# A pre-norm attention and feed-forward layer on eight cores: more token tiles in flight, groups copied out by ScalarE, all sums of the softmax on VectorE, norm units moved, half of the output projection inside the last pair of heads

**Profiler page.** How to read it: one execution, slowest core, us unless ns; L and a number is a source line. 1 busy time by engine, 2 the same in 40 slices (tenths; PEclk the granted TensorE clock), 3 DMA queues, 4 the chain that set the end, 5 groups by cost and what they waited for, 6 DMA issues and landing times.

```text
span 3194.7 us, 42393 instructions; the slowest of 8 cores (3188.2 to 3194.7 us)
## 1 busy us (share of the span) xinstructions
PE 2750.7 (86%) x14271; PEld 1115.7 (35%) x14368; DVE 1919.3 (60%) x1721; ACT 1469.3 (46%) x1254; POOL 1341.3 (42%) x775
## 2 busy tenths in 40 slices
PE   4668888888888888888888887549999999999999
PEld 2333333333333333333333332114444444444443
DVE  4446778778778777777777877873323232323233
ACT  4544555555565565565555556622521313131311
POOL 1215667667756766766666766770000000000000
PEclk9879999999999999999999998659999999999999
DMA  6532221121121122122022111540443525151614
GB/s 187 170 111 27 34 39 27 26 39 29 29 34 30 27 34 37 22 34 43 14 38 39 19 27 26 170 165 1 170 172 119 198 87 230 77 221 59 237 66 172
DMA packets 117361, 262.35 MB, mean 82 GB/s; under 512 B 77600, under 2 KB 83488, under 8 KB 93600
## 3 DMA queue, kind: packets, MB, share of 16 engines
q1 hardware_dynamic: 107648, 223.99, 21.4%
q0 software_dynamic: 9504, 35.66, 6.8%
HBM read 264.05 MB, written 20.73 MB: 89 GB/s over the span
## 4 chain that ended last, share of the span: by engine, by line
PE 65%; DVE 14%; issue 11%; ACT 7%; DMA 2%; DVEq 0%; SPq 0%; ACTq 0%; POOL 0%; POOLq 0%
PE PSA L455 22%; PE PSA L640 10%; PE PSA L618 9%; PE PSA L626 9%; DVE acc L910 6%; PE PSA L538 5%; PE PSA L513 4%; PE PSA L587 3%; ACT ptA L721 3%; ACT ptB L721 3%; DVE acc L907 1%; DVE tot L871 1%; DVE vt L819 1%; DVE stat L794 1%; DMA xst<-xb 1%
## 5 line engine op out<-in xcount | busy, mean ns | idle before, releaser
L721 ACT ACTIVATE ptA<-PSA,biasP 128x1536 bf16<-128x1536 f32 (+1 forms) x384 | 537.2, 1399 | 778.1 <-PE PSA L538 739.0
L910 DVE TENSOR_TENSOR acc<-acc,ptA 128x1024 f32<-128x1024 f32 x352 | 497.7, 1414 | 323.6 <-ACT ptA L721 321.3
L347 POOL TENSOR_TENSOR accp<-accp,ptA 128x512 f32<-128x512 f32 x224 | 484.7, 2164 | 488.0 <-ACT ptA L721 487.8
L910 DVE TENSOR_TENSOR acc<-acc,ptB 128x1024 f32<-128x1024 f32 x352 | 609.0, 1730 | 37.9 <-ACT ptB L721 33.1
L721 ACT ACTIVATE ptB<-PSA,biasP 128x1536 bf16<-128x1536 f32 (+1 forms) x384 | 534.2, 1391 | 0.0
L455 PE MATMUL PSA<-lnxT,wvb 128*128 128x512 bf16 x2048 | 471.1, 379 | 47.3 <-DVE vt L819 47.3
L455 PE MATMUL PSA<-lnxT,wkb 128*128 128x512 bf16 x1920 | 450.1, 386 | 63.5 <-DVE kc L808 49.9
L347 POOL TENSOR_TENSOR accp<-accp,ptB 128x512 f32<-128x512 f32 x224 | 463.3, 2068 | 0.6 <-ACT ptB L721 0.6
L538 PE MATMUL PSA<-qc,kc 64*128 64x512 bf16 x1024 | 296.8, 391 | 181.5 <-ACT ptB L721 129.1
L945 DVE SCALAR_TENSOR_TENSOR gub<-PSA,suc,gsil 128x1024 bf16<-128x1024 f32 x44 | 56.5, 1284 | 460.3 <-PE PSA L626 446.0
L513 PE MATMUL PSA<-ptA,vc 128*64 128x512 bf16 x1024 | 306.9, 403 | 4.5 <-ACT ptB L721 4.5
(11 more groups left out here) (96 smaller groups left out, 2771.3 us busy)
## 6 DMA issues: line engine op xcount, KB each, us to landing
wgi<-wg SPq DMA_DIRECT2D x44, 1024.0 KB, 7.5
wui<-wu SPq DMA_DIRECT2D x44, 1024.0 KB, 9.5
wdi<-wd SPq DMA_DIRECT2D x44, 1024.0 KB, 5.4
xst<-xb SPq DMA_DIRECT2D x32, 1024.0 KB, 7.0
wvb<-wv POOLq DMA_DIRECT2D x16, 512.0 KB, 5.3
wqb<-wq POOLq DMA_DIRECT2D x16, 512.0 KB, 6.8
woD<-wo POOLq DMA_DIRECT2D x16, 512.0 KB, 5.4
res<-xb SPq DMA_DIRECT2D x8, 1024.0 KB, 16.2
```

Of the source, the lines that this page charges most:

```text
L347: g.tensor_tensor(out=dst, in0=dst, in1=src, op=ALU.add).then_inc(g_sm, 1)
L721: s.activation(out=pt[V % 2][:, 0:w], in_=PSA[:, bank * 512:bank * 512 + w], func=AF.Exp, bias=biasP[p % 2][:, half:half + 1], scale=1.0). ...
L910: v.tensor_tensor(out=dst, in0=dst, in1=src, op=ALU.add).then_inc(v_sm, 1)
```

**Timings so far.**

| | before |
|---|---|
| median time | 3201.84 us (3200.91 to 3220.34) |
| profiled execution: time, span of its slowest core | 3196.65 us, 3194.7 us |
| busy share of the span, TensorE / VectorE / ScalarE / GpSimd | 86% / 60% / 46% / 42% |
| 0 to 80 us: TensorE busy, granted clock, data moved | 34.37 us, 0.94, 187 GB/s |
| 80 to 160 us: the same | 51.44 us, 0.81, 169 GB/s |
| 160 to 240 us: the same | 50.06 us, 0.74, 111 GB/s |
| 1000 to 1080 us: the same | 69.49 us, 1.00, 34 GB/s |
| 2160 to 2240 us: the same | 79.58 us, 1.00, 1 GB/s |
| 2480 to 3195 us (715 us): the same | 696.47 us, 1.00, 150 GB/s |

**Reference program.**

```python
def attn(x, Wq, bq, Wk, bk, Wv, bv, Wo, bo):      # x: (2, 4096, 2048), d = 32 groups of h = 64
    q, k, v = x @ Wq + bq, x @ Wk + bk, x @ Wv + bv
    to_heads = lambda t: t.reshape(B, S, d, h).transpose(0, 2, 1, 3)
    q, k, v = to_heads(q), to_heads(k), to_heads(v)
    weights = softmax(einsum('bdsh,bdth->bdst', q, k) / sqrt(32))
    feats = einsum('bdst,bdth->bdsh', weights, v).transpose(0, 2, 1, 3).reshape(B, S, F)
    return feats @ Wo + bo

def ffn(x, ...):                                   # hidden size 5632, weights stored as integers
    W = lambda wq, s: (wq - 128.0) * s[:, None]
    return (silu(x @ W(gate).T) * (x @ W(up).T)) @ W(down).T

x = x + attn(layernorm(x), ...)
x = x + ffn(layernorm(x), ...)
```

**Modification.**

- Stage A: four tile buffers for x in place of three, and all 32 tiles normalized on GpSimd (before: 16 on ScalarE, 16 on GpSimd). Copies out and transposing DMAs are issued a few tiles later.
- Main loop: groups in bank 7 are copied out by ScalarE, ahead of the exponentials of the visit, in place of VectorE. A third buffer takes values on their way to the transposing DMA.
- VectorE sums all two or three blocks of a visit; GpSimd sums none.
- The norm units (sums of squares of the next pair's keys and queries, a bound for the exponentials) move to visits (0, 2), (0, 7) and (1, 2) of a pair; their maxima are read at the start of the visit after, and only visits 4 and 9 wait for them.
- The columns of the first half of the output projection are computed in the visits of the last pair, 15 of their 16 terms, 10 matmuls or so a visit, into bank 7; the weights, the gathered features and the residual are loaded from the pair before on. What is left runs after the loop.

```diff
-UNIT_AT = {3: 0, 7: 1, 8: 2}
+UNIT_AT = {(0, 2): 0, (0, 7): 1, (1, 2): 2}
+OUTS = {}
+_o, _m = 0, 0
+for _v in range(NVIS - 24, NVIS):
+    if _o < 16:
+        _m1 = min(15, _m + PIECE[_v % 12])
+        OUTS[_v] = (_o, _m, _m1)
+        _o, _m = (_o + 1, 0) if _m1 == 15 else (_o, _m1)
...
-    acc = alloc("acc", [128, 2 * 1024], F32, at=T + 12288)
-    accp = alloc("accp", [128, 1024], F32, at=T + 20480)
+    acc = alloc("acc", [128, 6 * 512], F32, at=T + 12288)
-    xst = [alloc("xst%d" % i, [128, D], F32, at=T + 8192 * i) for i in range(3)]
+    xst = [alloc("xst%d" % i, [128, D], F32, at=T + 8192 * i) for i in range(4)]
...
     # GpSimd
         for n in range(32):
-            if n % 2:
-                g.wait_ge(s_sc, 3 * n + 3)
...
+            g.wait_ge(s_sc, 3 * n + 3)
+            if n >= 2:
+                g.wait_ge(t_tr, 2 * (n - 1))
+            g.tensor_scalar(out=xn[n % 2][:, :], in0=xst[n % 4][:, :], scalar1=rstd[n % 2][:, :],
+                            scalar2=shft[n % 2][:, :], op0=ALU.mult, op1=ALU.add).then_inc(g_nx, 1)
...
-            if NB[j] == 3:
-                for half, (s_x, pt) in enumerate(((s_xa, ptA), (s_xb, ptB))):
...
-                        g.tensor_tensor(out=dst, in0=dst, in1=src, op=ALU.add).then_inc(g_sm, 1)
...
     # DMA queue of SyncE
+            if p == NP - 2 and h == 1 and j == 5:
+                e.wait_ge(t_pr, MADE[-1])
                 e.wait_ge(d_wc, 16 * 16)
                 e.dma_start(out=wob[0][:, :], in_=woD[0].rearrange("r c x -> r (c x)")).then_inc(d_wo[0], 16)
+            if p == NP - 2 and h == 1 and j == 7:
+                e.wait_ge(d_ft[0], 16 * 15)
+                for q in range(NP - 1):
+                    e.dma_start(out=featsT[:, q * TO:q * TO + 512], in_=featsD[q][:, 0:512]).then_inc(d_fl[0], 16)
+                for i in range(4):
+                    e.dma_start(out=res[:, i * D:(i + 1) * D], in_=xb[i * 128:(i + 1) * 128, :]).then_inc(d_res[i], 16)
...
         e.wait_ge(t_av, NVIS)
-        e.dma_start(out=wob[1][:, :], in_=woD[1].rearrange("r c x -> r (c x)")).then_inc(d_wo[1], 16)
+        for c in (4, 12):
+            e.dma_start(out=wob[1][:, c * TO:(c + 4) * TO], in_=woD[1][:, c // 2:c // 2 + 2, :].rearrange(
+                "r c x -> r (c x)")).then_inc(d_wo[2], 16)
...
     # TensorE
+        def out_part(o, m0, m1):
+            tt, cb = o // 2, o % 2
+            if m0 == 0:
+                if o:
+                    t.wait_ge(v_op, o)
...
+            for fi in range(m0, m1):
+                k = t.matmul(bkf(7), featsT[:, fi * TO + tt * 128:fi * TO + (tt + 1) * 128],
+                             wob[0][:, fi * TO + cb * 512:fi * TO + (cb + 1) * 512],
+                             start=(fi == 0), stop=(fi == NP - 2))
...
-            if UNITS[V]:
+            if j in (4, 9) and UNITS[V]:
                 t.wait_ge(v_n, UNITS[V])
...
                 if m0 == 0:
-                    t.wait_ge(v_pr, r)
+                    t.wait_ge(*copied(RING[r - 1]))
...
+            if V in OUTS:
+                out_part(*OUTS[V])
...
     # ScalarE
+        def out_of(r):
...
+            s.activation(out=dst, in_=bkf(7), func=AF.Identity, bias=bias[:, p:p + 1],
+                         scale=scale).then_inc(s_pr, 1)
...
+            r = ends(V - 1)
+            if r is not None:
+                out_of(r)
             if V >= 2:
                 s.wait_ge(t_av, V - 1)
                 s.wait_ge(v_sm, 2 * (V - 1))
-                if P_ADDS[V - 1]:
-                    s.wait_ge(g_sm, P_ADDS[V - 1])
...
     # VectorE
-            r = ends(V - 1)
-            if r is not None:
-                out_of(r, 7)
+            if V - 1 in OUTS and OUTS[V - 1][2] == NP - 1:
+                out_part(OUTS[V - 1][0])
...
+            w = NB[j] * 512
             for half, (s_x, pt) in enumerate(((s_xa, ptA), (s_xb, ptB))):
                 v.wait_ge(s_x, V + 1)
-                dst = acc[:, half * 1024:(half + 1) * 1024]
-                src = pt[V % 2][:, 0:1024]
+                dst = acc[:, half * 1536:half * 1536 + w]
+                src = pt[V % 2][:, 0:w]
```

More of the change, by code:

```diff
@@ L74, in ends, with unit_in @@
     return PIECES[v][0] if v >= 0 and PIECES[v] and PIECES[v][2] == 16 else None
-UNIT_AT = {3: 0, 7: 1, 8: 2}
[L80 to L87, removed]
+UNIT_AT = {(0, 2): 0, (0, 7): 1, (1, 2): 2}
+def unit_in(v):
+    p, h, j = VISITS[v]
+    return UNIT_AT.get((h, j)) if p < NP - 1 else None
+UNITS = [sum(1 for v in range(V) if unit_in(v) is not None) for V in range(NVIS + 1)]
+OUTS = {}
[5 more added lines that the diff above has]
+        _o, _m = (_o + 1, 0) if _m1 == 15 else (_o, _m1)
+assert _o == 16
 def scored(p, block):
@@ L163, in build @@
     wqb = alloc("wqb", [128, D], BF16, at=S + 45056)
-    vt = [alloc("vt0", [128, 512], BF16, at=S + 49152), alloc("vt1", [128, 512], BF16, at=S + 50176)]
+    vt = [alloc("vt%d" % i, [128, 512], BF16, at=a) for i, a in enumerate((S + 49152, S + 50176))]
     sq = alloc("sq", [128, D], BF16, at=S + 51200)
@@ L177, in build @@
     assert T + 37888 <= 229344
-    xst = [alloc("xst%d" % i, [128, D], F32, at=T + 8192 * i) for i in range(3)]
-    xn = [alloc("xn%d" % i, [128, D], BF16, at=T + 24576 + 4096 * i) for i in range(2)]
+    xst = [alloc("xst%d" % i, [128, D], F32, at=T + 8192 * i) for i in range(4)]
+    xn = [alloc("xn0", [128, D], BF16, at=S + 28672), alloc("xn1", [128, D], BF16, at=T + 33792)]
     res = alloc("res", [128, 8 * D], F32, at=L)
@@ L259, in loaded, with copied @@
         return (d_wq if kind == "q" else d_wv), 16 * (p + 1)
+    def copied(it):
+        r = IDX[it]
+        return (v_pr, r + 1) if r < NA else (s_pr, r + 1 - NA)
     def pool(g):
@@ L335, in pool @@
                 g.dma_start(out=woD[p // 8][:, p % 8, :], in_=wo[p // 8][:, p % 8, :]).then_inc(d_wc, 16)
-            if NB[j] == 3:
-                for half, (s_x, pt) in enumerate(((s_xa, ptA), (s_xb, ptB))):
[L339 to L346, removed]
-                        g.tensor_tensor(out=dst, in0=dst, in1=src, op=ALU.add).then_inc(g_sm, 1)
-            if p == NP - 1 and h == 0 and j == 6:
+            if p == NP - 2 and h == 1 and j == 5:
                 g.wait_ge(t_pr, MADE[-1])
                 g.dma_start(out=bob[:, :], in_=bo.ap().unsqueeze(0).partition_broadcast(128)).then_inc(d_bo, 16)
[L351 to L357, removed]
+        g.wait_ge(d_bo, 16)
+        for i in range(8):
+            g.wait_ge(d_res[i], 16)
+            g.tensor_tensor(out=res[:, i * D:(i + 1) * D], in0=res[:, i * D:(i + 1) * D], in1=bob[:, :],
+                            op=ALU.add).then_inc(g_bo, 1)
         g.wait_ge(v_ft, 32)
@@ L389, in sync @@
             if n < 32:
[L390 to L397, removed]
+                if n >= 4:
+                    e.wait_ge(g_nx, n - 3)
+                e.dma_start(out=xst[n % 4][:, :], in_=xb[n * 128:(n + 1) * 128, :]).then_inc(d_x[n % 4], 16)
+            for it in STAGE_A[max(n - 6, 0)] if n < 32 else sum((STAGE_A[m] for m in range(26, 33)), []):
                 if it[0] == "v":
@@ L404, in sync @@
                 values(RING[r])
-            if h == 0 and j == 9 and p < NP - 1:
+            if h == 1 and j == 4 and p < NP - 1:
                 bound(p + 1)
@@ L413, in sync @@
                                 in_=ft[q % 2][:, :]).then_inc(d_ft[q % 2], 16)
[L414 to L424, removed]
@@ new lines, in sync @@
+            if p == NP - 1 and h == 0:
+                if j == 0:
+                    e.wait_ge(d_ft[1], 16 * 14)
+                    for q in range(NP - 2):
+                        e.dma_start(out=featsT[:, q * TO + 512:(q + 1) * TO],
+                                    in_=featsD[q][:, 512:1024]).then_inc(d_fl[1], 16)
+                if j == 7:
+                    e.wait_ge(d_ft[1], 16 * 15)
+                    q = NP - 2
+                    e.dma_start(out=featsT[:, q * TO + 512:(q + 1) * TO], in_=featsD[q][:, 512:1024]).then_inc(d_fl[2], 16)
+                    for i in range(4, 8):
+                        e.dma_start(out=res[:, i * D:(i + 1) * D], in_=xb[i * 128:(i + 1) * 128, :]).then_inc(d_res[i], 16)
+                    e.dma_start(out=wol[:, :], in_=woD[0][:, 7, 1024:2048]).then_inc(d_wo[1], 16)
+                    for c in (0, 8):
+                        e.dma_start(out=wob[1][:, c * TO:(c + 4) * TO], in_=woD[1][:, c // 2:c // 2 + 2, :].rearrange(
+                            "r c x -> r (c x)")).then_inc(d_wo[1], 16)
@@ L505, in weighted @@
             if h == 0:
-                for back in (1, 0):
+                for back in (2, 1, 0):
                     n = V_NUM[("v", p, (B0[j] + NB[j] - 1) // 4)] - back
                     if n >= 0:
-                        t.wait_ge(d_v[n % 2], 16 * (n // 2 + 1))
+                        t.wait_ge(d_v[n % 3], 16 * (n // 3 + 1))
             for s in range(NB[j]):
@@ L548, in tensor @@
                 denominators(V // 12 - 1)
-            if h == 0 and j in UNIT_AT and p < NP - 1:
```

(118 more changed lines are left out.)

105 lines of the change are left out of this document (50 added, 55 removed).

**Outcome.** New time over old: 0.9072, so faster.

The changed kernel takes 2908.0 us (median of 4 runs, 2907.04 to 2909.17) against 3201.38 us before; the ratio is 0.9072, 95% interval 0.9037 to 0.9107. The forecast was 2987 us, range 2915 to 3070 us.

A forecast was written before the change was run, and what follows sets the result against it. The prediction took TensorE to bound the main loop, with about 200 us of gaps in 1650 us. It summed 3202 - 110 (main loop) - 90 (loop end) - 15 (stage A) = 2987 us, range 2915 to 3070 us.

The forecast's parts named there:

- the three places of the gain: Whole kernel: savings of 110 us in the main loop, 90 us at its end and 15 us in stage A.
- Stage A: forecast 15 us: Stage A, moving 169 to 187 GB/s while it loads: a fourth buffer gains perhaps 15 us, since its tail stays.
- Main loop: forecast 110 us: Main loop, 30 passes: about 150 us of TensorE gaps lose their cause, about 45 us taken back, 110 us counted saved.
- exponentials start a little later ... I take back about 45 us there: Main loop, visits of few blocks or few matmuls: ScalarE's copies delay the exponentials, a price of about 45 us.
- End of the loop: forecast 90 us: Loop end: 240 of 512 output matmuls (51 us) fill TensorE's gaps, earlier operand fetches remove some 40 us; 90 us counted.
- the wait before the projection: End of the loop: fetching operands a pass earlier removes most of TensorE's wait before the output projection, some 40 us.
- The other side: Main loop: ScalarE and VectorE become a chain every visit waits for, 2.5 us more a pass, about 3205 us; slower 0.03.

**Why the prediction was right in direction and wrong in size.**

The forecast, 2987 us with a range down to 2915, had the direction and the three places of the gain; the measured 2908.0 us lies 7 us below the range. One place was missed by 59 us, one by 64, and one was overcounted by 51.

**Stage A: forecast 15 us, measured 74; a misread limit.** The step that failed was "stage A moves 169 to 187 GB/s while it loads; a fourth buffer gains perhaps 15 us": the rate was taken for a limit. It was a result. Stage A ran as a closed chain of 13.57 us for two tiles: VectorE, which works in order, stood behind the copy of a projection group that TensorE was still multiplying (81.1 us before 13 such copies) and took the statistics of the next tile only then. With nothing but the copies moved two tiles later in VectorE's order, and the transposing transfers four tiles later behind them, the kernel before took 0.9817 of its time, and the first exponential came at 194.76 us in place of 257.8; the whole change reaches 183.5. From 60 to 120 us the core then moved 249 GB/s, and 284 with the whole change, against 171 before. The Trainium skill, "PSUM — Partial Sum Buffer", Engine vs sequencer instructions, says that the queues of ScalarE, VectorE and GpSimd are strict FIFO; the 81.1 us in this trace agree. The deferral stood in the list of changes, and was passed over.

**Main loop: forecast 110 us, measured 174; the right gaps, a wrong deduction.** The prediction named the gaps, those behind VectorE's copies of bank 7 (118 us between 300 and 1950 us, with the query groups) and behind the norm maxima (45 us). All of them went. The step that failed is the size of "exponentials start a little later ... I take back about 45 us there": ScalarE's copy takes 0.69 us, not 0.59, and still TensorE's wait for the exponentials is 53.7 us in 1500 us after the change and was 43.2 in 1650 before, so about 14 us were given back (53.7 less 43.2 x 1500 / 1650), 31 fewer than the sum has; the sum also left out the 11 us before the query groups. TensorE's idle time in pairs 0 to 14 fell from 235.2 to 71.8 us; that is the main cause of the result.

The prediction gave each part its own gaps, as if they could be had one by one. Runs with single parts show that they could not:

| copies on | sums of the third block on | norm units | first pass of a pair, us | TensorE idle in it, us | granted clock in it | second pass, us |
|---|---|---|---|---|---|---|
| VectorE | GpSimd | old places (kernel before) | 60.5 | 9.1 | 1.00 | 55.9 |
| VectorE | VectorE | old places | 60.4 | 7.4 | 0.97 | 55.6 |
| ScalarE | GpSimd | old places | 60.9 | 7.1 | 0.94 | 51.7 |
| ScalarE | VectorE | old places | 55.8 | 4.6 | 1.00 | 51.7 |
| ScalarE | GpSimd | new places | 54.4 | 3.5 | 1.00 | 51.8 |
| ScalarE | VectorE | new places (kernel after) | 52.5 | 1.7 | 1.00 | 51.8 |

Idle time and clock are those of one first pass near the middle of the loop. The second pass, which then holds no norm unit or one at its start with slack, is put right by the copies alone. In the first pass the copies alone bring nothing, for two reasons. The wait for the maxima grows, from 41.8 to 79.9 us between 300 and 1900 us: once a pair GpSimd's sum, behind its squares, holds up ScalarE's exponentials by 2.7 us, VectorE reads the maxima only after the sum of those exponentials, and TensorE waits 3.8 us for them. And behind that wait the granted clock was 0.50 for 4 us, the level of 1.2 GHz, and 0.94 over the pass: TensorE's idle time fell by 2.0 us, and its matmuls took 2.4 us longer. Either relief, GpSimd rid of the sums or the units moved, then brings 5 to 6.5 us, with the clock back at 1.00, and both together 8.4. The sums on VectorE alone brought 0.4 us a pair, there too with a lower clock in the first pass (0.97), which took back 1.6 of the 1.7 us that TensorE was less idle. That VectorE could carry them was foreseen rightly: 1536 columns take 1.76 us, 1.8 estimated.

**End of the loop: forecast 90 us, measured 39; the wait was in another place.** The prediction took TensorE's idle time between 2000 and 2160 us for "the wait before the projection". There was hardly one: the projection's first matmul came at 2138.5 us, 5 us after the last pass's totals. Most of the idle time lay inside the last pass, which ended at 2133.3 us and took 79.9 us, 51.3 of them idle, against 50.0 us, 22.5 of them idle, for the pass before it. The busy times and the waits of that pass, kernel before (first row the pass before, for comparison; PE, PEld, DVE, ACT, POOL busy, then clock, DMA share, GB/s):

```profile
2003.40:2053.40 50.00, 27.51 (x136) 6.79 (x134) 37.91 (x28) 34.03 (x28) 32.47 (x18) 0.67 0.63 209
2053.40:2133.30 79.90, 28.60 (x132) 6.76 (x128) 78.00 (x28) 33.93 (x28) 75.26 (x26) 0.56 0.31 105
```

```profile
ACT ptA L721 <- DVE acc L910: 38.7, 8, 8.8
```

```profile
L356 POOL TENSOR_TENSOR res<-res,bob 128x2048 f32<-128x2048 f32 x8 | 43.2, 5411 | 0.0
```

The same 28 VectorE instructions lasted 78.00 us in place of 37.91, beside eight bias additions of 5.4 us on GpSimd, and the exponentials waited 38.7 us for them. Transfers do not explain it: the DMA share was 0.31 in this pass and 0.63 in the one before it. With all sums moved to VectorE, so that GpSimd made only the bias additions there, the two passes of the last pair still took 131.4 us together, 129.9 before. The change kept these additions and only moved them to the pass before, which rose to 86.7 us, while the last fell to 52.3: a net +9 us. With the additions cut to 64 of 2048 columns, the last pair fell by 25 us, from 139.0 to 114.1 us on the same core. So the failed step is the 40 us counted for that wait; the other 51 us, 240 of the projection's 512 matmuls moved into the last pair, came true: the stretch behind the loop is 48.1 us shorter.

**The other side, a chain of ScalarE and VectorE in every visit, did not appear.** The second pass takes 51.8 us, with VectorE busy 1251 us of 1571 in pairs 0 to 14, less than its 1374 us before, although it sums a third more blocks: the copies took 147 us with them (1227 us with the copies alone moved), and the third block added only 3 us to that (1230 us with the norm units in their old places), since without GpSimd's sums beside it an add takes less (1.22 us for 1024 columns, 1.89 beside one). That other way's own figure does not add up: 2.5 us more in each of 30 passes, less the 90 us at the end, makes 3187 us and not 3205.

**What to carry to other kernels.**

Before a transfer rate is taken for a limit, follow the chain of waits around one turn of the stage: if no transfer stands in it, look for an engine that works in order and holds the next turn's first step behind this turn's last, and move that last step a turn or two later. Gaps of one engine with two causes in the same stretch are not two separate gains: taking one away alone may only feed the other, so price them together, and read the granted clock beside the idle time, since here a longer single wait was followed by matmuls at half the clock. Work that is parked on GpSimd "beside" VectorE should be checked by what VectorE's own instructions take in that stretch.

**What the runs showed of the hardware.**

A VectorE add of two operands in SBUF beside a long GpSimd addition was not slowed in proportion, it stood until that one ended: 1.76 us for 1536 columns alone, 6.05 us beside a GpSimd addition of 2048 columns, whose eight took 4.5 to 6.0 us each. That add began 1.6 us behind the start of a GpSimd addition that lasted from 1772.65 to 1778.66 us, and ended at 1780.28 us, 1.6 us after it. The Trainium skill, "SBUF — State Buffer", SBUF: two separate sides, calls the ports that the two engines share an exclusive lock, held for the whole instruction; these durations agree.

In stage A one core moved 284 GB/s for 60 us with its DMA engines 0.97 busy, all eight cores loading, where 171 GB/s at a share of 0.51 had looked like a rate to live with.

TensorE's granted clock in stage A, 0.81 of full speed between 60 and 120 us with TensorE busy 40.74 us of 60, was 1.00 there after the change with 56.25 us busy. The 1.00 is the level of 2.4 GHz all through, the 0.81 a mean of stretches at 2.4 and at 1.2 GHz (1.00 and 0.50 in windows of 3 us). In the main loop, with the copies moved to ScalarE alone, TensorE stood still for 3.8 us once a pair, and from 1064 to 1068 us, right behind such a wait, the clock was 0.50; the kernel after has no such wait, and 1.00.
